# Chunks 0 and 1 projected out and normalised inside the second scan, products of ones in the search rounds, and one-hots by tile number on ScalarE

**Trace summary.** How to read it: one execution, slowest core, us unless ns; L and a number is a source line. 1 busy time by engine, 2 the same in 40 slices (tenths; PEclk the granted TensorE clock), 3 DMA queues, 4 the chain that set the end, 5 groups by cost and what they waited for, 6 DMA issues and landing times.

```text
span 424.6 us, 3489 instructions
## 1 busy us (share of the span) xinstructions
PE 280.7 (66%) x1012; PEld 146.8 (35%) x1012; DVE 326.7 (77%) x518; ACT 169.6 (40%) x261; POOL 276.4 (65%) x170
## 2 busy tenths in 40 slices
PE   7899608697849667888668889783733237998000
PEld 3344203242313222333223327461623114887000
DVE  5979999999999999999999995487466670222146
ACT  1587993333333433534344462645500000543004
POOL 4922896999999993999999922238200006788724
PEclk9999956999897796989897699896655556999755
DMA  7389051365553665235643100001530001474463
GB/s 187 123 230 340 24 183 60 112 186 197 194 173 129 198 216 179 84 116 196 188 178 130 49 0 0 3 0 50 163 92 0 0 0 39 114 176 37 67 168 99
DMA packets 33212, 49.69 MB, mean 117 GB/s; under 512 B 5574, under 2 KB 22700, under 8 KB 33196
## 3 DMA queue, kind: packets, MB, share of 16 engines
q1 hardware_dynamic: 29772, 45.24, 33.5%
q0 software_dynamic: 3424, 4.26, 5.6%
HBM read 43.92 MB, written 5.57 MB: 117 GB/s over the span
## 4 chain that ended last, share of the span: by engine, by line
DVE 29%; POOL 24%; issue 22%; PE 10%; ACT 6%; DMA 4%; POOLq 3%; DVEq 1%; SPq 0%; ACTq 0%
POOL DB L564 9%; DVE PS L1026 8%; POOL ffn_sum_rows L613 5%; POOL DB L541 4%; DVE PS L1036 4%; DVE DB L1029 3%; POOL DB L604 3%; PE PS L1351 2%; DMA ffn_sum_rows<-DB,idx 2%; PE PS L1525 2%; DVE DB L1034 2%; POOLq L582 2%; DVE PS L984 1%; POOL rs L574 1%; DVE BC L1173 1%
## 5 line engine op out<-in xcount | busy, mean ns | idle before, releaser
L1432 PE MATMUL PS<-DB,ident 128*128 128x512 f32 x256 | 135.5, 682 | 50.6 <-POOL DB L541 36.2
L564 POOL TENSOR_TENSOR DB<-DU,BC 128x2048 f32<-128x2048 f32 x31 | 139.7, 4523 | 3.6 <-PE PS L1432 2.9
L1432 PEld LDWEIGHTS PS<-DB,ident 128*128 128x128 f32 x256 | 53.5, 218 | 132.1 <-issue 71.3
L1026 DVE TENSOR_TENSOR_SCAN PS<-PS,DB 128x1024 f32<-128x1024 f32 x32 | 73.0, 2280 | 1.2 <-ACT PS L708 1.1
L708 ACT ACTIVATE PS<-DT,aneg 128x1024 f32<-128x1024 f32 x32 | 35.8, 1118 | 66.0 <-DVE DB L1029 63.5
L717 ACT ACTIVATE PS<-DT,aneg 128x1024 f32<-128x1024 f32 x32 | 35.7, 1117 | 44.3 <-DVE DB L1038 26.0
L541 POOL TENSOR_TENSOR DB<-DB,BC 128x1024 f32<-128x1024 f32 x19 | 44.8, 2360 | 6.9 <-DVE DB L1034 6.9
L604 POOL DMA_INDIRECT DB<-ffn_in_rows,idx x16 | 15.5, 969 | 48.5 <-DVE idx L1260 43.9
L1034 DVE TENSOR_TENSOR_SCAN DB<-PS,DB 128x1024 f32<-128x1024 f32 x19 | 43.3, 2279 | 0.0
L1029 DVE TENSOR_TENSOR DB<-PS,BC 128x1024 f32<-128x1024 f32 x32 | 39.2, 1225 | 1.1
L1036 DVE TENSOR_TENSOR_SCAN PS<-PS,DB 128x1024 f32<-128x1024 f32 x13 | 29.7, 2288 | 0.0
(11 more groups left out here) (205 smaller groups left out, 453.0 us busy)
## 6 DMA issues: line engine op xcount, KB each, us to landing
BC<-bc_rows SPq DMA_DIRECT2D x64, 512.0 KB, 4.7
DA<-in_L_ffn_W_dram SPq DMA_DIRECT2D x16, 256.0 KB, 3.9
DB<-ffn_sum_rows SPq DMA_DIRECT2D x8, 256.0 KB, 3.9
ffn_sum_rows<-zero POOLq DMA_DIRECT2D x4, 384.0 KB, 4.8
X<-in_L_attn_x_dram SPq DMA_DIRECT2D x4, 256.0 KB, 3.9
ffn_in_rows<-DB SPq DMA_DIRECT2D x4, 256.0 KB, 2.4
out_dram<-DB SPq DMA_DIRECT2D x4, 256.0 KB, 2.5
XA<-in_L_attn_conv_w_dram SPq DMA_DIRECT2D x1, 512.0 KB, 4.6
```

The lines of the kernel that those rows point to most:

```text
L564: pool.tensor_tensor(DB[:, i, :, :], DU[:, b, :, :], BC[:, i, 0, :].unsqueeze(1).broadcast_to([P, H, T]), ALU.mult).then_inc(s_input_term, 1)
L1026: dve.tensor_tensor_scan(states[0], states[0], DB[:, i, 0, :], 0.0, ALU.mult, ALU.add).then_inc(s_states_first_half, 1)
L1432: last = pe.matmul(PS[:, 2 * hc + h, :], ident[:, :], DB[:, i, h, hc * CH:(hc + 1) * CH], start=(k % NS == 0), stop=False, skip_group_chec ...
```

**Timings so far.**

| | before |
|---|---|
| time, median of 3 (lowest to highest) | 426.89 us (426.06 to 427.08) |
| profiled execution, time / span | 426.34 us / 424.6 us |
| granted TensorE clock, mean of the span | 0.816 |
| VectorE busy | 326.7 us, 77% of the span |
| TensorE busy (matmul) | 280.7 us, 66% |
| GpSimd busy | 276.4 us, 65% |
| ScalarE busy | 169.6 us, 40% |
| first scan, second scan on VectorE | about 60 to 161 us, 163 to 255.5 us |
| gates 2 and 3 to the logits | 256.7 to 305.7 us |
| search rounds | 309.4 to 332.6 us |
| ScalarE, one tile of 128 x 128 float32 normed | 0.48 us |

**Computes.**

```python
# x: (2, 1024, 128)
def mamba(xn):
    x_in, z = split(xn @ in_proj_w.T)                # 256 channels each
    x_conv = silu(causal_conv4(x_in) + conv_b)
    dt_low, B_ssm, C_ssm = split(x_conv @ x_proj_w.T)
    dt = softplus(dt_low @ dt_proj_w.T + dt_proj_b)
    for t in range(T):                               # per sequence, channel and state
        h = h * exp(dt_t * A) + (dt_t * u_t) * B_t   # u = x_conv
        y_t = sum_over_states(h * C_t)
    y = (y + x_conv * D) * silu(z)
    return y @ out_proj_w.T

def attn(x):
    x = x + mamba(rmsnorm(x))
    h = square(relu(rmsnorm(x) @ c_fc_w.T))
    return x + h @ c_proj_w.T

def ffn(x):
    prob = softmax(x @ Ws + bs).T                    # (8, 2048)
    vals, routes = top_k(prob, 256)
    h = gelu(x[routes] @ W1 + b1)
    return zeros.at[routes].add((h @ W2 + b2) * vals)

x = x + layernorm(attn(layernorm(x)))
x = x + layernorm(ffn(layernorm(x)))
```

**Change tried.**

- TensorE projects chunks 0 and 1 out (into banks 0 and 1) at the turn of the sequences, ahead of the z products; both z products use banks 2 and 3, so the second waits until ScalarE has copied the first. The first sum of the second sequence waits for both residuals.
- VectorE adds residuals 0 and 1 after the second state of the second sequence. ScalarE makes their squares and their normed rows between the decays, and GpSimd their scales in its queue at the tenth state (k = NS + 9). ScalarE's first norms start in the first scan.
- State 29's second half is multiplied by C on VectorE and no longer on GpSimd.
- Behind the second scan only chunks 2 and 3 are projected out. TensorE turns chunks 0 and 1 and makes chunk 0's first product ahead of that, and the queues of VectorE and ScalarE are reordered to match. The banks of a chunk follow `bank(c)`, and x2, hn and the discarded squares lie in other memory.
- Each search round gets three products of ones, 128 x 512 each, behind its counts.
- The one-hots multiplied by the tile number (16 instructions of 128 x 128 in bf16) move from VectorE to ScalarE.

```diff
     POOL_STATES = tuple(k for k in range(B * NS) if (k < NS - 1 and k % (2 * RING) in (1, 2, 3, 5, 7)) or
-                        (NS <= k < B * NS - 2 and k % RING in (1, 2, 3)))
+                        (NS <= k < B * NS - 3 and k % RING in (1, 2, 3)))
     XP = 4
...
         ALL = NT * DM
-        x2 = lent(BCf, 2 * ALL, NC, CT, DM)
-        hn = lent(DBf, 1 * ALL, NC, CT, DM)
+        x2 = lent(DAf, NC * CH, NC, CT, DM)
+        hn = XA[:, :, :].rearrange("p (c t) d -> p c t d", c=NC)
         hnT = lent(DBf, 2 * ALL, NC, CH)
...
         xb = lent(DBf, 0, NC, CT, DM)
-        sq = lent(BCf, 3 * ALL, NC, CT, DM)
         ssq = sb("ssq", [P, NC, CT])
...
-            return (2 * c + 4) % 8
+            return (2 * c + NC) % (2 * NC)
...
         s_z_taken = sem("z_taken")
+        s_low_one_hots = sem("low_one_hots")
+        s_tile_one_hots = sem("tile_one_hots")
+        s_hn_on_scalar = sem("hn_on_scalar")
         s_y_first_chunk = sem("y_first_chunk")
...
+            def rms_scales(c):
+                pool.wait_ge(s_x2_squares, c + 1)
+                pool.tensor_scalar(vv2[:, c, :], ssq[:, c, :], RMS_EPS, None, ALU.add)
+                pool.drain()
+                pool.tensor_tensor(rs2[:, c, :], vv2[:, c, :], expn[:, 0:CT], ALU.pow).then_inc(s_rms2_scales, 1)
+
             def second_half_times_c(k):
...
                     pool.wait_ge(s_dt_u, 1 + HC)
+                if k == NS + 9:
+                    rms_scales(0)
+                    rms_scales(1)
                 pool.wait_ge(s_b_slot_loaded[i], 16 * (k // RING + 1))
...
                     second_half_times_c(k)
-            for c in range(NC):
-                pool.wait_ge(s_x2_squares, c + 1)
-                pool.tensor_scalar(vv2[:, c, :], ssq[:, c, :], RMS_EPS, None, ALU.add)
-                pool.drain()
-                pool.tensor_tensor(rs2[:, c, :], vv2[:, c, :], expn[:, 0:CT], ALU.pow).then_inc(s_rms2_scales, 1)
+            rms_scales(2)
+            rms_scales(3)
...
                 act.wait_ge(s_z_product, c + 1)
-                act.copy(SZ[:, 1, :, hc * CH:(hc + 1) * CH], PS[:, 2 * hc:2 * hc + 2, :]).then_inc(s_z_taken, 1)
+                act.copy(SZ[:, 1, :, hc * CH:(hc + 1) * CH], PS[:, 2:4, :]).then_inc(s_z_taken, 1)
...
                     last.then_inc(s_ln1, 1)
+
+            def squares(c):
+                act.wait_ge(s_x2, c + 1)
+                for j in range(CT):
+                    last = act.activation(hn[:, c, j, :], x2[:, c, j, :], ACT.Square, scale=float(DM) ** -0.5,
+                                          accum_out=ssq[:, c, j:j + 1])
+                last.then_inc(s_x2_squares, 1)
+
+            def rms_norm(c):
+                act.wait_ge(s_rms2_scales, c + 1)
+                for j in range(CT):
+                    last = act.activation(hn[:, c, j, :], x2[:, c, j, :], ACT.Identity, scale=rs2[:, c, j:j + 1])
+                last.then_inc(s_hn_on_scalar, 1)
+
+            def take_normed(c):
+                act.wait_ge(s_hn_turned, c + 1)
+                act.copy(hnT[:, c, :], PS[:, bank(c) + 1, :]).then_inc(s_hn_t, 1)
...
                 decay_second(k)
-            act.wait_ge(s_dt, NC)
-            act.wait_ge(s_ln1_shifts, 1)
+                if k == RING:
+                    act.wait_ge(s_dt, NC)
+                    act.wait_ge(s_ln1_shifts, 1)
+                if k >= RING and k - RING < HC * CT:
+                    first_norm(k - RING)
             for k in range(NS, B * NS):
...
                 decay_second(k)
-                if k == NS + 1:
+                if k == NS + 2:
                     take_z(2)
                     take_z(3)
-                elif k > NS + 1:
-                    first_norm(k - NS - 2)
+                if k == NS + 3:
+                    squares(0)
+                if k == NS + 4:
+                    squares(1)
+                if k == NS + 11:
+                    rms_norm(0)
+                if k == NS + 12:
+                    rms_norm(1)
+                if NS + 5 <= k < NS + 9:
+                    first_norm(HC * CT + 2 * (k - NS - 5))
+                    first_norm(HC * CT + 2 * (k - NS - 5) + 1)
             silu_taken_z(2)
             silu_taken_z(3)
-            first_norm(NT - 2)
-            first_norm(NT - 1)
-
-            def squares(c):
-                act.wait_ge(s_x2, c + 1)
-                for j in range(CT):
-                    last = act.activation(sq[:, c, j, :], x2[:, c, j, :], ACT.Square, scale=float(DM) ** -0.5,
-                                          accum_out=ssq[:, c, j:j + 1])
-                last.then_inc(s_x2_squares, 1)
-
-            def take_normed(c):
-                act.wait_ge(s_hn_turned, c + 1)
-                act.copy(hnT[:, c, :], PS[:, 2 * c + 1, :]).then_inc(s_hn_t, 1)
...
                 act.wait_ge(s_fc_product, c + 1)
-                act.activation(rel[:, c, :, :], PS[:, 2 * c:2 * c + 2, :], ACT.Relu).then_inc(s_relu, 1)
+                act.activation(rel[:, c, :, :], PS[:, bank(c):bank(c) + 2, :], ACT.Relu).then_inc(s_relu, 1)
...
                 act.wait_ge(s_ffn_in_turned, c + 1)
-                act.copy(xbT[:, c, :], PS[:, 2 * c + 1, :]).then_inc(s_ffn_in_t, 1)
-
-
-            squares(0)
-            squares(1)
-            squares(2)
+                act.copy(xbT[:, c, :], PS[:, bank(c) + 1, :]).then_inc(s_ffn_in_t, 1)
+
+
             take_normed(0)
             take_normed(1)
+            relu(0)
+            squares(2)
             squares(3)
-            relu(0)
+            relu(1)
             take_normed(2)
-            relu(1)
             take_normed(3)
...
             act.activation(LG[:, :, :], LG[:, :, :], ACT.Exp).then_inc(s_exp_logits, 1)
+
+            for half in range(2):
+                act.wait_ge(s_low_one_hots, half + 1)
+                for t in range(half * NT // 2, (half + 1) * NT // 2):
+                    last = act.activation(ohv[:, t, 1, :, :].rearrange("p e l -> p (e l)"),
+                                          ohl[:, t, :, :].rearrange("p e l -> p (e l)"), ACT.Copy, scale=float(t))
+                last.then_inc(s_tile_one_hots, 1)
...
                 dve.tensor_tensor(x2[:, c, :, :], XA[:, c * CT:(c + 1) * CT, :],
-                                  PS[:, NC + c, :].rearrange("p (t d) -> p t d", t=CT), ALU.add).then_inc(s_x2, 1)
+                                  PS[:, c if c < HC else bank(c), :].rearrange("p (t d) -> p t d", t=CT), ALU.add).then_inc(s_x2, 1)
...
             gate(1)
-            for k in range(NS + 1, B * NS):
+            scan(NS + 1)
+            residual(0)
+            residual(1)
+            for k in range(NS + 2, B * NS):
                 scan(k)
...
                 dve.wait_ge(s_relu, c + 1)
-                dve.tensor_tensor(rel[:, c, :, :], PS[:, 2 * c:2 * c + 2, :], rel[:, c, :, :], ALU.mult).then_inc(s_relu_squared, 1)
+                dve.tensor_tensor(rel[:, c, :, :], PS[:, bank(c):bank(c) + 2, :], rel[:, c, :, :], ALU.mult).then_inc(s_relu_squared, 1)
...
                 dve.tensor_tensor(x2[:, c, :, :], x2[:, c, :, :],
-                                  PS[:, 2 * c, :].rearrange("p (t d) -> p t d", t=CT), ALU.add)
+                                  PS[:, bank(c), :].rearrange("p (t d) -> p t d", t=CT), ALU.add)
                 dve.drain()
...
             gate(3)
-            residual(0)
-            residual(1)
-            rms_normed(0)
-            rms_normed(1)
+            squared(0)
             residual(2)
             residual(3)
+            second_stats(0)
             rms_normed(2)
             rms_normed(3)
-            squared(0)
             squared(1)
-            second_stats(0)
+            second_stats(1)
             squared(2)
-            second_stats(1)
+            third_stats(0)
             squared(3)
-            third_stats(0)
             second_stats(2)
...
                 dve.tensor_tensor(LG[:, :, c * CT:(c + 1) * CT].rearrange("p e t -> p t e"),
-                                  PS[:, 2 * c, 0:CT * E].rearrange("p (t e) -> p t e", t=CT),
+                                  PS[:, bank(c), 0:CT * E].rearrange("p (t e) -> p t e", t=CT),
                                   bsr[:, :].unsqueeze(1).broadcast_to([P, CT, E]), ALU.add)
...
                 for dst, part in ((ohl, lob), (ohh, hib)):
-                    dve.tensor_tensor(dst[:, ts, :, :],
-                                      iota_b[:, 0:LO].unsqueeze(1).unsqueeze(1).broadcast_to([P, NT // 2, E, LO]),
-                                      part[:, :, ts].rearrange("p e t -> p t e").unsqueeze(3).broadcast_to([P, NT // 2, E, LO]),
-                                      ALU.is_equal)
+                    last = dve.tensor_tensor(dst[:, ts, :, :],
+                                             iota_b[:, 0:LO].unsqueeze(1).unsqueeze(1).broadcast_to([P, NT // 2, E, LO]),
+                                             part[:, :, ts].rearrange("p e t -> p t e").unsqueeze(3).broadcast_to([P, NT // 2, E, LO]),
```

(45 more changed lines are left out.)

**After the run.** Change in run time: -0.55%.

| | before | after |
|---|---|---|
| time, median (lowest to highest) | 427.06 us (426.06 to 429.58), 14 runs | 424.83 us (423.55 to 426.5), 14 runs |
| profiled execution, time / span | 426.34 / 424.6 us | 423.97 / 422.2 us |
| granted TensorE clock, mean of the span | 0.816 | 0.848 |

The ratio to the kernel before is 0.9945, 95% interval 0.9926 to 0.9964. That is 2.3 us faster, where 5.4 us had been forecast; 424.83 us lies inside the range of 417.0 to 426.0 us.

What follows compares the result with a forecast made beforehand. VectorE and GpSimd were taken to bound the second scan almost equally, with one dependent chain across all engines behind it; 3.8 - 6.5 - 3.0 + 0.3 = -5.4 us gave 421.5 us, range 417.0 to 426.0 us.

Steps and rivals of the forecast that it cites:

- The second scan: From the turn of the sequences to the scan's last VectorE gates: ends about 3.8 us later, by the slower engine.
- the slack: GpSimd's input term at the turn ended 4.8 us before VectorE's use; starting about 4.6 us later uses that up.
- State 29's product on VectorE: Within the scan of the second sequence: VectorE gains one product of 1.2 us, while the slower engine sets the end.
- Behind the scan: Out-projections and expansion after the last gates: two projections remain instead of four, squares and scales come sooner; about 6.5 us back.
- Search rounds: Ten threshold rounds: three products of ones in each lift the clock for most rounds, about 0.3 us each, 3 us together.
- One-hots: After the ranks: sixteen on ScalarE at 0.3 to 0.48 us take longer, so ScalarE ends last; 0.3 us lost.

**Why the prediction was right in direction and wrong in size.**

The main cause of the outcome: the part of the change that moves work into the second scan gives almost nothing net. It lengthens the scan by 7.04 us, because GpSimd is held up at two places and what it is late passes to the end of the scan almost whole, and it shortens what follows by 6.84 us. The gain of 2.3 us comes from the search rounds and the one-hots. The kernel before with these two parts alone took 423.58 us (ratio 0.9913), the whole change 424.83 us (0.9945).

**The second scan, forecast 3.8 us longer, measured 7.04 us: this step failed, and in it the slack.** The forecast rightly said that GpSimd gets its first free buffer late at the turn of the sequences (4.6 us, measured 16.23 - 11.08 = 5.15 us), and that the root-mean-square scales of chunks 0 and 1 hold its queue (3.5 us, measured 3.35 us). Both show at the end of the scan. With the scales behind GpSimd's last input term, and ScalarE's normed rows behind the last decay, the scan was 3.23 us shorter and the kernel took 420.98 us (0.9853). With the out-projections at the turn cut to one tile of four and the first z copy one state earlier, GpSimd had its first buffer 3.08 us sooner, the scan was 3.08 us shorter, and the kernel took 421.84 us (0.987).

What failed is the slack that was set against them: the time by which one of GpSimd's input terms lies ready in the ring of four buffers before VectorE scans that state. The forecast took the 4.8 us by which the first input term behind the turn had been ready before its use, let it swallow the lateness of the turn whole, and charged only the scales; its own terms give 4.6 + 3.5 - 4.8 = 3.3 us, and it does not say where the rest of its 3.8 us comes from. But GpSimd had no pause in the kernel before, and its lead over VectorE shrank on the way: 4.8 us at state 20, 2.9 us at state 26, about 2.0 us at state 30. The slack that counts is the smallest, 2.0 us. With the forecast's own lateness that gives 8.1 - 2.0 = 6.1 us; with the measured lateness 5.15 + 3.35 - 2.0 = 6.5 us. The 0.5 us that are left to 7.04 us lie between input term 30 and its use: there VectorE still makes state 29's product, which the change gave it.

**State 29's product on VectorE, 1.2 us, forecast as hidden under the slower GpSimd: borne out for the most part.** About 0.7 us of it is hidden and 0.5 us is not. A rival reading, that the product lengthens the scan by all of its 1.2 us, falls: with the product back on GpSimd the kernel took 425.66 us (0.9957), no less; VectorE then waited 0.85 us for input term 30, and the gate waited 2.50 us and not 1.22 us for TensorE.

**Behind the scan, forecast 6.5 us back, measured 6.84 us.** The trace shows what had been named: half of the out-projections (3.73 us where 7.31 us stood), chunk 0's expansion, ReLU and square ahead of them, and third statistics ahead of the last square. The last projection ends 4.8 us sooner after gate 2 (25.2 us against 30.0 us); the other 2.1 us are gained behind it. No run has this part alone, so how the 6.84 us split over the three is not shown.

**Search rounds, forecast 3.0 us, measured 1.5 us (1.7 us with the ranks behind them): right in mechanism, half in size.** The forecast was that three products of ones in each of the ten rounds raise TensorE's clock and save 0.3 us a round. They do raise the clock: the mean granted clock over the rounds is 0.84 and not 0.50, that is, TensorE mostly runs at 2.4 GHz and not 1.2 GHz. The changed kernel without them had 0.50 again and took 426.99 us (0.9989). But only six of ten rounds ran at the upper level in this trace, and there the counts took 0.69 us and not 0.94 us: 6 x 0.25 = 1.5 us, against ten times 0.3 us. Rounds 1 and 2 still ran at the lower level, and in rounds 7 and 8 it came back.

**One-hots, forecast 0.3 us lost, measured 1.54 us gained: this step had the wrong sign.** Sixteen small VectorE instructions went to ScalarE, which the forecast expected to end last there, at 0.3 to 0.48 us for each; 0.48 us is the price of a float32 tile normed with scale and bias read from memory. With a constant scale and no bias they took 0.21 us each in a row (1.70 us for eight), and each half ran beside VectorE's products, so both engines were through at about 344.7 us. The clock has no part in it: in the changed kernel without the products of ones this stage took the same 7.84 us. The Trainium skill, page "ScalarE: Activation LUTs", section "What ACT_TABLE_LOAD costs", says that such an instruction with immediate scale and bias takes 186 ns plus 0.833 ns an element, that each operand read by pointer adds about 93 ns, and that back-to-back ones overlap by about 93 ns. The trace agrees: the estimate from these figures is 186 + 107 = 293 ns beside the measured mean of 294 ns, and 200 ns apart beside 0.21 us; the 0.48 us rows have two pointer operands.

The terms as measured give 7.04 - 6.84 - 1.72 - 1.54 = -3.1 us in the profile. The profiled execution was 0.75 us late ahead of all of them, so the first gather starts 2.33 us earlier. Against the forecast of -5.4 us the scan cost 3.2 us more and the rounds gave 1.3 us less (with the ranks), while the one-hots gave 1.8 us more and the stage behind the scan 0.3 us more. That the time lies inside the stated range is partly luck: without the 1.84 us that the one-hots gave against the forecast it would be 424.83 + 1.84 = 426.7 us, an estimate, and the range ended at 426.0 us.

What stays open: how the lateness at the turn splits between TensorE's out-projections and the place of ScalarE's copy. In the changed kernel the first z product ended at 170.5 us and the copy, behind a decay, began at 170.74 us, so both bound it together, and one experiment changed both. Open too is why the clock fell in rounds 7 and 8.

**What to carry to other kernels.**

Where two engines run a pipeline through a ring at nearly the same pace, walk the slack state by state and charge a delay against the smallest value on the way (here 2.0 us), not against the one where the delay begins (4.8 us); the surplus passes to the end microsecond for microsecond. Small instructions that do not feed the loop (here two scales of 3.35 us with their gaps) belong behind the last turn of the slower engine's queue: moving them there, with ScalarE's rows that need them, took the changed kernel from 0.9945 to 0.9853 of the kernel before. And work moved under a loop is worth only what it shortens behind the loop less what it adds inside it, so test that part of a change by itself.

**What the runs showed of the hardware that I had not expected.**

- Two scales over 128 x 4 elements held GpSimd for 3.35 us in all, more than a whole product of 128 x 1024 elements (2.36 us): two powers of 1.04 us each, and the rest in two additions and the gaps around them, the longest 0.67 us.
- The granted clock fell to 0.50 in the middle of the rounds (325.3 to 327.5 us) although TensorE had the same products to make in each round; just ahead, between rounds 5 and 6, TensorE had idled for 1.65 us. With the scales moved, the same pause of 1.65 us stood at the same place and the eight rounds from the third on all ran at the upper level, so the pause alone does not explain the fall. Six or eight of ten rounds ran fast in the profiles shown here, and which ones differed too.
- With nearly the same work ahead of it, gate 0 began between 160.6 and 163.6 us in the profiles shown here, so a shift of under 2 to 3 us in absolute times says nothing by itself here.
